# Layer 1's weights turned and quantised beside the expert blocks, its ternary feed-forward one unrolled stage, a collect step one chunk earlier

## The chip, the cores and the metric

The kernel runs on one core of a Trainium2 chip. The core has five engines that run their own instruction streams and meet only at semaphores: PE (TensorE, matmuls and transposes, writes PSUM), ACT (ScalarE), DVE (VectorE), POOL (GpSimd) and SP (SyncE, which issues DMAs). The metric is the device time of one execution in microseconds; lower is better.

## The reference

Two layers work on x of 32 batches, 100 rows, 256 columns (B, S, D). Each layer has a cross-attention over a context of 1444 rows per batch and a feed-forward part; each reads the normalised x and is added to x with a gain. Layer 0: masked attention, then a mixture of 16 experts (four per row, inner width 176) beside a shared expert (704). Layer 1: attention that keeps the 54 best scores of a row, then a feed-forward whose weights are quantised to three values.

```python
def ternary_quant(w):
    scale = jnp.mean(jnp.abs(w)) + EPS
    q = jnp.clip(jnp.round(w / scale), -1.0, 1.0) * scale
    return w + jax.lax.stop_gradient(q - w)
# layer 1, feed-forward: W_up, W_gate [1024, 256], W_down [256, 1024]
up = jnp.einsum('bsd,ed->bse', x, ternary_quant(W_up))
gate = jnp.einsum('bsd,ed->bse', x, ternary_quant(W_gate))
return jnp.einsum('bse,de->bsd', jax.nn.silu(up) * gate, ternary_quant(W_down))

x = x + tanh(g_xattn[0]) * L0_xattn(layernorm(x), ctx, mask)
x = x + tanh(g_ffn[0])   * L0_ffn(layernorm(x), ...)
x = x + tanh(g_xattn[1]) * L1_xattn(layernorm(x), W_qkv, W_o, ..., ctx, ctx, 54)
x = x + tanh(g_ffn[1])   * L1_ffn(layernorm(x), W_up, W_gate, W_down)
```

## The kernel before

The program is a row of stages, called from L3086 on, each a block of five engine streams that ends when all five have ended. x (XN) stays in SBUF. The stages that the change touches:

**share_and_route** (L1671) runs the shared expert over eight groups of four batches (400 rows), six chunks of 128 hidden columns each: PE makes a chunk's gate and up (hidden, L1920), ACT the silu (L2055) and a rounded copy HH, DVE the product and the remainder HL, PE projects a chunk that lies two back into two banks Y (project, L1933). Beside it, PE turns the next group's rows, and gate_logits (L1874) makes their router scores once ACT has signalled `plain`, the first thing that rows_high (L2003) does in chunk 1. A group's output leaves Y by collect (L2024, copies at L2031 and L2032), which ACT runs in chunk 2 of the next group; project of chunk 0 waits for it. The copies go into a tile that shares its memory with XT, so they first wait for the readers of XT.

**experts** (L2260) runs 115 blocks of 128 gathered rows. PE's order in a block: turn_rows of a block two ahead (L2322), gate_up of the next (L2330), turn_hidden (L2339), and down (L2348) of the block before. ACT scales an output (YO, L2386), copies the turned rows (XT, L2374) and makes the silu (L2379); DVE multiplies (L2419), copies the turned hidden (HT, L2425) and adds up a row weight (L2416). X, GU, H and Y have two PSUM banks each, all eight. SP loads each block's rows six blocks ahead (L2302), and two early context tiles for the stage after at blocks 20 and 30. place_outputs (L2394) runs on DVE in every second block from 10 on.

**attend_clipped** (L1192) is layer 1's attention for 32 batches. It loads W_qkv's queries and W_o, turns them on PE (L1399) and copies them on ACT (L1426) before its first batch.

**find_redo** (L1645) is a small block that counts rows whose choice of 54 could not be proved. **attention(1)** (L478) repeats them exactly behind a branch on that count; with these inputs it is skipped. **clear_moe_sems** (L88) is a block of its own that resets the semaphores that the stages share.

**feed_forward(1)** (L2427) has two blocks. The first normalises all rows (L2622), turns them (L2570), splits them (XH L2600, XL L2633) and loads the weights. The second sums the absolute weights (L2945), compares and combines (L2965, L2966), turns the ternary weights on PE (L2803, L2813) and copies them on ACT (L2906, L2911); then it runs eight groups of eight chunks as the shared expert does, two groups written out and three turns of a loop of two groups (over_groups, L2720): hidden (L2830), silu (L2929), the product (L3030), HL (L3001), project (L2850), collect on DVE (L3012), turn_out (L2860) in the last chunk of the next group, and update of x (L3023) behind it. SP stores four batches at a time (L2734).

## Time and profile before

| what | us |
|---|---|
| three runs: median (lowest, highest) | 1567.16 (1566.63, 1569.92) |
| the profiled execution, its own time | 1566.2 |
| its span, first to last instruction | 1564.5 |
| PE, DVE, ACT, POOL busy | 1386.9, 924.7, 685.4, 403.4 |
| mean granted clock of TensorE | 0.95 |

The span is 1.7 us shorter than the execution's own time, and the median is 1 us above that. PE is busy for 89% of the span. In the profile's forty slices PE is at 9 nearly everywhere; the low slices are the starts and ends of stages, one of them near slice 35, where its clock also falls. A row of the timeline gives a start, a duration, the engine, the line and, in brackets, how long the engine had been idle and what released it.

### The profile page before, as it was taken

The numbers are of one execution on the slowest core, as the hardware profiler recorded it, in microseconds if no ns is written. First come the engines' busy times: TensorE is split into PE (matmuls) and PEld (weight loads), VectorE is DVE, ScalarE is ACT, GpSimd is POOL, SyncE is SP. The second block draws the span as 40 slices with busy tenths as digits, with TensorE's granted clock in tenths as the row PEclk, the third lists the DMA queues.
The fourth block names the chain that finished last, engine by engine and source line by source line (L and its number), as shares of the span: only waits on it lengthen the run. The fifth ranks groups of instructions, "written<-read, shape, count | busy, mean of one in ns | idle before, by whom it ended". The sixth has DMA issues, their size and how long they took to land. (4 is left out here: it accounts for less than half of the span.)

```text
span 1564.5 us, 26888 instructions
## 1 busy us (share of the span) xinstructions
PE 1386.9 (89%) x8114; PEld 1114.1 (71%) x8114; DVE 924.7 (59%) x3109; ACT 685.4 (44%) x1463; POOL 403.4 (26%) x422
## 2 busy tenths in 40 slices
PE   4999948888897999999947999999999998539997
PEld 2666638888885777777635777878787787439997
DVE  4555435455543443233237888888888888465665
ACT  2444424444432444444334555555555654124443
POOL 3100024554550000000055435344444311100000
PEclk9999969999998999999968999999999999659999
DMA  5433142333342443333351333333333320200001
GB/s 142 130 101 95 57 141 80 91 106 90 87 135 77 149 147 109 112 109 110 96 180 45 133 101 138 103 138 106 131 113 112 121 77 1 83 0 8 25 21 31
DMA packets 101082, 149.87 MB, mean 96 GB/s; under 512 B 17305, under 2 KB 88586, under 8 KB 96842
## 3 DMA queue, kind: packets, MB, share of 16 engines
q1 hardware_dynamic: 84426, 120.97, 24.3%
q0 software_dynamic: 16512, 27.14, 6.2%
q8 instruction: 71, 1.16, 0.3%
q14 instruction: 73, 0.60, 0.1%
HBM read 111.08 MB, written 36.92 MB: 95 GB/s over the span
## 5 line engine op out<-in xcount | busy, mean ns | idle before, releaser
L1296 POOL DMA_INDIRECT a1c_GY<-rows_y,POS x128 | 145.4, 1136 | 333.5 <-POOLq L2265 296.6
L1383 PE MATMUL a1c_O<-a1c_PT,a1c_CR 128*128 128x100 f32 x1536 | 198.5, 274 | 0.0
L1383 PEld LDWEIGHTS a1c_O<-a1c_PT,a1c_CR 128*128 128x128 f32 x1536 | 187.6, 194 | 0.9 <-ACT a1c_PT L1426 0.8
L1341 PE MATMUL a1c_S<-a1c_T,a1c_Q 128*100 128x482 f32 (+1 forms) x384 | 162.2, 572 | 1.8 <-ACT a1c_Q L1426 1.0
L2335 PE MATMUL e_GU<-WG,e_XT 128*128 x460 | 157.5, 465 | 0.1
L1426 ACT ACTIVATE a1c_T<-a1c_ring 128x512 f32<-128x512 f32 x192 | 113.6, 598 | 90.7 <-PE a1c_ring L1365 90.0
L2419 DVE TENSOR_TENSOR e_HS<-e_HS,e_GU 128x176 f32<-128x176 f32 x115 | 38.9, 338 | 185.0 <-ACT e_HS L2379 185.0
L1308 POOL TENSOR_SCALAR a1c_sure<-a1c_left,a1c_fin,gains 100x1 f32<-100x1 f32 x32 | 61.2, 1911 | 266.7 <-DVE a1c_fin L1576 266.7
L1852 POOL DMA_INDIRECT rows_x<-m_XROW,POS x96 | 98.2, 1023 | 94.4 <-DVE m_XROW L2158 66.9
L1365 PE MATMUL a1c_ring<-ident,a1c_CR 128*128 128x128 f32 x768 | 117.2, 279 | 4.1 <-ACT a1c_XT L1426 3.3
L2352 PE MATMUL e_Y<-WD,e_HT 88*128 x460 | 118.3, 379 | 0.0
L1341 PEld LDWEIGHTS a1c_S<-a1c_T,a1c_Q 128*100 128x100 f32 x384 | 61.3, 166 | 78.3 <-issue 76.0
L1538 DVE TENSOR_TENSOR a1c_F<-a1c_SC 100x736 f32<-100x736 f32 x64 | 58.6, 917 | 72.8 <-ACT a1c_SC L1449 72.8
L1365 PEld LDWEIGHTS a1c_ring<-ident,a1c_CR 128*128 128x128 f32 x768 | 91.6, 149 | 9.0 <-issue 5.1
L2335 PEld LDWEIGHTS e_GU<-WG,e_XT 128*128 128x128 f32 x460 | 79.2, 192 | 25.8 <-issue 1.7
L2386 ACT ACTIVATE e_YO<-e_Y,e_weight 128x256 f32<-128x256 f32 x115 | 54.4, 473 | 87.9 <-PE e_Y L2352 87.9
L1443 ACT ACTIVATE a1c_EXPS<-a1c_SC,a1c_neg 100x1444 f32<-100x1444 f32 x32 | 48.0, 1499 | 92.5 <-DVE a1c_neg L1585 92.5
L2352 PEld LDWEIGHTS e_Y<-WD,e_HT 88*128 88x128 f32 x460 | 78.2, 190 | 6.4
L3030 DVE TENSOR_TENSOR f_HS<-f_HS,f_U 128x400 f32<-128x400 f32 x64 | 36.5, 571 | 70.1 <-ACT f_HS L2929 69.9
L1548 DVE MAX8 a1c_K<-a1c_F 100x8 f32<-100x46 f32 (+2 forms) x224 | 74.5, 334 | 0.0
L2929 ACT ACTIVATE f_HS<-f_G,f_half_s 128x400 f32<-128x400 f32 x64 | 38.0, 595 | 78.0 <-PE f_U L2830 78.0
L2379 ACT ACTIVATE e_HS<-e_GU 128x176 f32<-128x176 f32 x115 | 36.5, 317 | 80.4 <-PE e_GU L2335 80.4
(355 smaller groups left out, 3198.8 us busy)
## 6 DMA issues: line engine op xcount, KB each, us to landing
a1c_CR<-in_ctx_dram SPq DMA_DIRECT2D x32, 1408.0 KB
p_CR<-in_ctx_dram SPq DMA_DIRECT2D x128, 128.0 KB, 2.1
e_XR<-rows_x SPq DMA_DIRECT2D x115, 136.0 KB, 2.1
rows_y<-e_YO SPq DMA_DIRECT2D x115, 128.0 KB, 1.7
a1c_CR<-_ffn_expert_gate_up_dram SPq DMA_DIRECT2D x16, 352.0 KB
out_dram<-XN SPq DMA_DIRECT2D x8, 400.0 KB
a1c_CR<-n_L_ffn_expert_down_dram SPq DMA_DIRECT2D x16, 176.0 KB, 4.4
rows_x<-a1c_CR SPq DMA_DIRECT2D x1, 2176.0 KB, 9.7
```

Source lines behind the costliest of these rows:

```text
L1296: pool.indirect_dma_start(GY[b % FLY][0:S, k, :], None, rows_y, bass.IndirectOffsetOnAxis(POS[0:S, b * TOP_EXPERTS + k:b * TOP_EXPERTS + k ...
L1308: pool.tensor_scalar(sure[0:S, b:b + 1], left[0:S, b:b + 1], thr, gains[0:S, 1:2], ALU.is_le, ALU.mult).then_inc(pool_chain, 1)
L1341: last = pe.matmul(SP[n][0:S, 0:w], Q[:, k, :], T[:, k, c0:c0 + w], start=k == 0, stop=k == KD - 1)
L1365: last = pe.transpose(out_[:, c * P:(c + 1) * P], CR[b % NCR][:, c0 + c, k * P:(k + 1) * P], ident[:])
L1383: last = pe.matmul(OB[:, k * S:(k + 1) * S], CR[b % NCR][:, c, k * P:(k + 1) * P], PT[:, c, :], start=c == 0, stop=c == MC - 1)
L1426: act.activation(out_, ring_of(kind, b, n)[:, 0:cols_].rearrange("p (c s) -> p c s", c=out_.shape[1]), ACT.Copy, **how).then_inc(ring_free, 1)
L1538: return linked(dve.tensor_tensor(dst, src[0:S, 0:w], src[0:S, w:2 * w], ALU.max if n % 2 == 0 else ALU.min))
L1548: return linked(dve.max(K[b % 2][0:S, HF[2] + 8 * n:HF[2] + 8 * n + 8], src[0:S, at:at + w]))
L1852: pool.indirect_dma_start(rows_x, bass.IndirectOffsetOnAxis(POS[0:S, b * TOP_EXPERTS + k:b * TOP_EXPERTS + k + 1], 0), XROW[r % 3][0:S, i, ...
L2335: last = pe.matmul(GUP[i % 2][:, 0:2 * EI], XT[i % 2][:, k, :], WG[:, bass.ds(e, 1), k, :].rearrange("p a n -> p (a n)"), start=k == 0, st ...
L2352: last = pe.matmul(YP[i % 2][:, 0:D], HT[i % 2][0:EH, k, :], WD[0:EH, bass.ds(e, 1), k, :].rearrange("p a n -> p (a n)"), start=k == 0, st ...
L2386: act.activation(YO[j % NY][:], YP[j % 2][:, 0:D], ACT.Copy, scale=weight[:, j:j + 1]).then_inc(y_read, 1)
```

## The change

Layer 1's attention and feed-forward weights get tiles that live for the whole kernel (AW, TW, TD, tern_scale). They are loaded, summed, quantised, turned and copied inside experts, at given block numbers: loads at blocks 1 to 7, turning of W_qkv and W_o at 4 and 5, sums of absolutes at 12 to 17, one matmul for the totals at 19, the scales at 21, twelve quantising passes over half a weight at 22 to 33, and twelve turnings at 36 to 47. place_outputs moves to blocks from 50 on, the early context loads to 60 and 70. X and H get one PSUM bank each instead of two, and two spare banks take the turned weights. attend_clipped loses its weight work and takes over the count of find_redo. A clear_moe_sems block stands ahead of the guarded attention. feed_forward is one block of eight groups written out, in which the next group's rows are normalised, turned and split beside the chunks; collect is on ACT in chunk 1, turn_out in chunk 4. In share_and_route, collect runs in chunk 1, ahead of rows_high, into other memory. The diff, cut to its core; in the new feed_forward silu, project, the splits and the products are as before, with the ternary weights in TW and TD:

```diff
+TD = LATER[:, NT * 2 * KD * P:].rearrange("p (c d) -> p c d", c=NT)
+AW = keep("AW", [P, 2, KD, D])
+tern_scale = keep("tern_scale", [P, 8])
 picking = whole.enter_context(ExitStack())
 EH = EI // 2
...
-            dve.tensor_scalar(exact[0:S, :], sure[0:S, :], 0.0, None, ALU.not_equal)
-def find_redo():
...
+dve.wait_ge(chain, linked(dve.tensor_scalar(exact[0:S, :], sure[0:S, :], 0.0, None, ALU.is_equal)))
+dve.tensor_scalar(redo_gain[0:S, :], exact[0:S, :], gains[0:S, 1:2], None, ALU.mult)
+dve.tensor_reduce(count[0:S, 0:1], exact[0:S, :], AX.X, ALU.add).then_inc(counted, 1)
 dve.wait_ge(total_full, 1)
-dve.tensor_scalar(count[:, 1:2], total[:, :], 0.5, None, ALU.is_ge).then_inc(redo_step, 1)
-dve.wait_ge(redo_step, 3)
+dve.wait_ge(chain, linked(dve.tensor_scalar(count[:, 1:2], SP[0][:, 0:1], 0.5, None, ALU.is_ge)))
 dve.tensor_copy(any_redo[:], count[:, 1:2])
...
-YF = XT
+def YF(g, k):
+    if g == NG - 1:
+        return XT[:, k, :]
+    return (WG, WD)[k][:, E - 1, :, :].rearrange("p a b -> p (a b)")[:, 0:GT]
...
-if g + 2 < NG:
-    wait_filled(act, "l", g + 2)
-    act.wait_ge(x_low, g + 3)
-act.copy(YF[:, 0, :], Y_[0][:, 0:GT])
-act.copy(YF[:, 1, :], Y_[1][:, 0:GT]).then_inc(y_read, 1)
+act.copy(YF(g, 0), Y_[0][:, 0:GT])
+act.copy(YF(g, 1), Y_[1][:, 0:GT]).then_inc(y_read, 1)
...
-if c == 2 and g:
+if c == 1 and g:
     collect(g - 1)
 if c == 1 and g + 1 < NG:
     rows_high(g + 1)
...
-XTP, GUP, HTP, YP = ([bank(f"{n}{u}") for u in range(2)] for n in ("X", "GU", "H", "Y"))
+XTP, HTP = [bank("X")] * 2, [bank("H")] * 2
+spare = [bank("spare0"), bank("spare1")]
...
+AW_AT, SUM_AT, CUT_AT = 4, 12, 22
+TURN_AT = CUT_AT + 12 + 2
+    if AW_AT <= i < AW_AT + 2:
+        return i - AW_AT
+    if TURN_AT <= i < TURN_AT + NT + NT // 2:
+        return 2 + i - TURN_AT
+    return None
...
-if i in (20, 30):
-    b = i // 10 - 2
-    sp.wait_ge(iota_s, 3)
+if i == 1:
+    sp.dma_start(wraw[:, 0, :, :], W_qkv[0:D, :].rearrange("(c p) d -> p c d", p=P)).then_inc(wraw_in, 16)
+    sp.dma_start(wraw[:, 1, :, :], W_o.rearrange("(c p) d -> p c d", p=P)).then_inc(wraw_in, 16)
+if i in (3, 5):
+    sp.dma_start((RG, RU)[i // 2 - 1], (W_up, W_gate)[i // 2 - 1].rearrange("(c p) d -> p c d", p=P)).then_inc(raw_in, 16)
+if i == 7:
+    sp.dma_start(RD, W_down.rearrange("(k p) i -> p k i", p=P)).then_inc(raw_in, 16)
+if i in (60, 70):
+    b = (i - 60) // 10
+    sp.wait_ge(spare_full, 2 + NT + NT // 2)
+    sp.wait_ge(cleared, 2)
     load_context(sp, b, EARLY[b], ctx_early[b])
...
+pool.wait_ge(spare_full, 2 + NT + NT // 2)
 for c in EARLY:
-    pool.memset(c[:, MC - 1, :], 0.0).then_inc(iota_s, 1)
+    pool.memset(c[:, MC - 1, :], 0.0).then_inc(cleared, 1)
...
-if i >= 2:
-    pe.wait_ge(x_read, i - 1)
+if i >= 1:
+    pe.wait_ge(x_read, i)
...
-if i >= 2:
-    pe.wait_ge(h_read, i - 1)
+if i >= 1:
+    pe.wait_ge(h_read, i)
...
+def turn_weights(n):
+    if n >= 2:
+        pe.wait_ge(spare_free, n - 1)
+    out_ = spare[n % 2]
+    if n < 2:
+        pe.wait_ge(wraw_in, 32)
+        parts = [wraw[:, n, c, k * P:(k + 1) * P] for k in range(KD) for c in range(KD)]
+    elif n < 2 + NT:
+        pe.wait_ge(cut, 10)
+        parts = [raw[:, n - 2, k * P:(k + 1) * P] for raw in (RG, RU) for k in range(KD)]
+    else:
+        pe.wait_ge(cut, 12)
+        c0 = 2 * (n - 2 - NT)
+        parts = [RD[:, k, (c0 + i) * P:(c0 + i + 1) * P] for i in range(2) for k in range(KD)]
+    for at, part_ in enumerate(parts):
+        last = pe.transpose(out_[:, at * P:(at + 1) * P], part_, ident[:])
+    last.then_inc(spare_full, 1)
...
+if i == SUM_AT + 7:
+    pe.wait_ge(summed, 6)
+    pe.wait_ge(spare_free, 2)
+    pe.matmul(spare[0][:, 0:6], ones[:], part[:].rearrange("p m h -> p (m h)"), start=True, stop=True).then_inc(tot, 1)
+if turned_at(i) is not None:
+    turn_weights(turned_at(i))
...
+n = turned_at(i - 1)
+if n is not None:
+    act.wait_ge(spare_full, n + 1)
+    if n < 2:
+        act.copy(AW[:, n, :, :], spare[n % 2][:, :].rearrange("p (k d) -> p k d", k=KD)).then_inc(spare_free, 1)
+    elif n < 2 + NT:
+        act.copy(TW[:, n - 2, :, :], spare[n % 2][:, :].rearrange("p (m u) -> p m u", m=2 * KD)).then_inc(spare_free, 1)
+    else:
+        c = 2 * (n - 2 - NT)
+        act.copy(TD[:, c:c + 2, :], spare[n % 2][:, :].rearrange("p (c d) -> p c d", c=2)).then_inc(spare_free, 1)
...
+def half_of(m, h):
+    raw = (RG, RU, RD)[m]
+    return raw[:, h * NT // 2:(h + 1) * NT // 2, :].rearrange("p c d -> p (c d)") if m < 2 else raw[:, h, :]
...
+def quantise(n):
+    m, h = n // 4, n // 2 % 2
+    w = half_of(m, h)
+    if n:
+        dve.wait_ge(cut, n)
+    if n % 2 == 0:
+        dve.tensor_scalar(TM[:], w, half_s[:, 9 + m:10 + m], None, ALU.is_lt).then_inc(cut, 1)
+    else:
+        dve.scalar_tensor_tensor(out=w, in0=w, scalar=half_s[:, 6 + m:7 + m], in1=TM[:], op0=ALU.is_gt, op1=ALU.subtract).then_inc(cut, 1)
...
-    place_outputs((i - 10) // 2)
+if SUM_AT <= i < SUM_AT + 6:
+    m, h = (i - SUM_AT) // 2, (i - SUM_AT) % 2
+    dve.wait_ge(raw_in, 48)
+    dve.tensor_reduce(part[:, m, h:h + 1], half_of(m, h), AX.X, ALU.add, apply_absolute_value=True).then_inc(summed, 1)
+if i == SUM_AT + 9:
+    scale_of_weights()
+if CUT_AT <= i < CUT_AT + 12:
+    if i == CUT_AT:
+        dve.wait_ge(spare_full, 2)
+    quantise(i - CUT_AT)
+if i % 2 == 0 and 50 <= i < 50 + 2 * (B * TOP_EXPERTS // PIECE):
+    place_outputs((i - 50) // 2)
...
+def turn_rows(g, k):
+    pe.wait_ge(normal, g + 1)
+    if g:
+        pe.wait_ge(x_low, 2 * (g - 1) + k + 1)
+    if g >= 3:
+        pe.wait_ge(x_new, 2 * (g - 3) + k + 1)
+    for i in range(GB):
+        last = pe.transpose(ring[k][:, i * S:(i + 1) * S], XHAT[g % 2][0:S, i, k * P:(k + 1) * P], ident[0:S, 0:S])
+    last.then_inc(x_full, 1)
...
+def hidden(g, c):
+    i = NT * g + c
+    if c == 0:
+        pe.wait_ge(x_low, 2 * g + 2)
+    if i >= 2:
+        pe.wait_ge(mid, i - 1)
+    for m, bk in enumerate((G_[c % 2], U_[c % 2])):
...
+def turn_out(g, half):
+    pe.wait_ge(y_read, g + 1)
+    if g + 2 < NG:
+        pe.wait_ge(x_low, 2 * (g + 2) + half + 1)
+    if g:
+        pe.wait_ge(x_new, 2 * (g - 1) + half + 1)
+    for i in range(2):
+        for k in range(KD):
+            last = pe.transpose(ring[half][0:S, i * D + k * P:i * D + (k + 1) * P],
+                                YF[g % 2][:, k, (2 * half + i) * S:(2 * half + i + 1) * S], ident[:])
+    last.then_inc(o_full, 1)
...
+for k in range(KD):
+    turn_rows(0, k)
+for g in range(NG):
+    for c in range(NT):
+        hidden(g, c)
+        if c >= 2:
+            project(g, c - 2)
+        elif g:
+            project(g - 1, NT - 2 + c)
+        if c == 1 and g + 1 < NG:
+            for k in range(KD):
+                turn_rows(g + 1, k)
+        if c == 4 and g:
+            for half in range(2):
+                turn_out(g - 1, half)
+project(NG - 1, NT - 2)
+project(NG - 1, NT - 1)
+for half in range(2):
+    turn_out(NG - 1, half)
...
+def collect(g):
+    act.wait_ge(y_full, g + 1)
+    if g >= 2:
+        act.wait_ge(o_full, 2 * (g - 1))
+    act.copy(YF[g % 2][:, 0, :], Y_[0][:, 0:GT])
+    act.copy(YF[g % 2][:, 1, :], Y_[1][:, 0:GT]).then_inc(y_read, 1)
...
+if c == 1 and g:
+    collect(g - 1)
+if c == 1 and g + 1 < NG:
+    for k in range(KD):
+        rows_high(g + 1, k)
...
+def update(g, half):
+    dve.wait_ge(o_full, 2 * g + half + 1)
+    for i in range(2):
...
+        if i:
+            split_low(i - 1)
+        if c == 1 and g + 1 < NG:
+            for k in range(KD):
+                rows_low(g + 1, k)
+        if c == 3 and g + 2 < NG:
+            normalise(g + 2)
+        if c in (4, 5) and g:
+            update(g - 1, c - 4)
+split_low(NT * NG - 1)
+for half in range(2):
+    update(NG - 1, half)
...
 attend_clipped()
 early_use.close()
-find_redo()
+clear_moe_sems()
 attention(1, guard=any_redo[0:1, 0:1])
-feed_forward(1)
+feed_forward()
```

## Rows read from the trace of the kernel before

**Rows 1.** Busy time by stretch: PE, PEld, DVE, ACT, POOL, granted clock, DMA share, GB/s.
```profile
500.00:780.00 280.00, 279.34 (x1344) 206.53 (x1342) 100.45 (x511) 118.05 (x335) 0.00 (x0) 1.00 0.38 118
...
1360.00:1400.00 40.00, 13.01 (x58) 9.26 (x57) 31.82 (x48) 6.63 (x13) 0.00 (x0) 0.50 0.00 1
1442.50:1480.00 37.50, 37.50 (x216) 37.26 (x214) 23.07 (x47) 16.15 (x32) 0.00 (x0) 1.00 0.08 23
1402.00:1404.00 2.00, 2.00 (x15) 2.00 (x14) 0.00 (x0) 1.64 (x4) 0.00 (x0) 0.72 0.00 0
```

**Rows 2.** Timeline from feed_forward's first normalise to its third hidden chunk.
```profile
1350.81 1.38 DVE L2622 TENSOR_SCALAR f_XHAT<-XN,MV,RSTD 100x256 f32<-100x256 f32 x4 [1.16 <-POOL RSTD L3047]
...
1351.60 1.59 PE L2570 MATMUL f_G<-ident,f_XHAT 100*128 100x100 f32 x8 [7.97 <-DVE f_XHAT L2622]
...
1353.19 0.57 DVE L2633 TENSOR_TENSOR f_XL<-f_G,f_XH 128x400 fp32r<-128x400 f32 x1 [1.00 <-ACT f_XH L2600]
...
1388.39 2.35 DVE L2966 SCALAR_TENSOR_TENSOR f_RG<-f_RG,f_half_s,f_TM 128x2048 f32<-128x2048 f32 x1
...
1398.22 0.69 PE L2803 MATMUL f_G<-ident,f_RG 128*128 128x128 f32 x2 [12.16 <-DVE f_RD L2966]
...
1404.13 1.04 PE L2813 MATMUL f_G<-ident,f_RD 128*128 128x128 f32 x8
1405.01 1.04 PE L2813 MATMUL f_U<-ident,f_RD 128*128 128x128 f32 x8
...
1407.04 0.45 PE L2830 MATMUL f_G<-f_XH,f_WH 128*128 128x400 f32 x1 [0.99 <-ACT f_DH L2911]
...
1411.46 0.45 PE L2830 MATMUL f_G<-f_XH,f_WH 128*128 128x400 f32 x1 [1.26 <-DVE f_HS L3030]
```

**Rows 3.** DMA issues: tensor, bytes, median us from issue to landing.
```profile
f_RD<-in_L_ffn_W_down_dram SPq DMA_DIRECT2D x1, 1024.0 KB, 9.7
```

**Rows 4.** Timeline of experts, its start, and one block.
```profile
486.20 6.96 SPq L2302 DMA_DIRECT2D e_XR<-rows_x  x7
...
500.50 0.38 PE L2327 MATMUL e_X<-ident,e_XR 128*128 128x128 f32 x2
...
603.57 0.36 ACT L2374 COPY e_XT<-e_X 128x256 f32<-128x256 f32 x1
604.40 0.38 PE L2344 MATMUL e_H<-ident,e_HS 128*88 128x128 f32 x2
...
604.95 0.34 DVE L2419 TENSOR_TENSOR e_HS<-e_HS,e_GU 128x176 f32<-128x176 f32 x1 [1.73 <-ACT e_HS L2379]
605.21 0.41 DVE L2425 COPY e_HT<-e_H 88x256 f32<-88x256 f32 x1
...
605.49 0.38 PE L2327 MATMUL e_X<-ident,e_XR 128*128 128x128 f32 x2
```

**Rows 5.** Waits of PE in 240 to 480 us: total, times, longest.
```profile
PE m_Y L1939 <- ACT a1c_CR L2032: 13.2, 7, 1.9
```

**Rows 6.** Timeline of share_and_route, chunk 1 of a group.
```profile
301.94 0.87 ACT L2006 ACTIVATE m_XH<-a1c_CR 128x800 fp32r<-128x800 f32 x1
302.02 1.50 PE L1879 MATMUL m_R<-m_gwT,a1c_CR 128*100 128x17 f32 x16
```

**Rows 7.** Timeline of ACT at attend_clipped's start.
```profile
801.22 0.91 ACT L1426 ACTIVATE a1c_W<-a1c_ring 128x256 f32<-128x256 f32 x3
...
803.27 0.60 ACT L1426 ACTIVATE a1c_T<-a1c_ring 128x512 f32<-128x512 f32 x1 [0.53 <-PE a1c_ring L1365]
```

**Rows 8.** Waits of SP's queue, whole span.
```profile
SPq L89 <- PEq L89: 5.8, 2, 3.0
```

**Rows 9.** Chain of waits that ended last, in order of time, feed_forward's loop.
```profile
1442.07 0.87 PE f_Y L2860 x8
```

**Rows 10.** Timeline of DVE at feed_forward's end.
```profile
1553.24 1.66 DVE L3023 SCALAR_TENSOR_TENSOR XN<-f_Y,f_half_s,XN 100x256 f32 x4
...
1554.82 0.56 DVE L3001 TENSOR_TENSOR f_HL<-f_HS,f_HH 128x400 fp32r<-128x400 f32 x1
```

More of the change, by code:

```diff
@@ L713, in prep @@
                                     for k2 in range(KD):
-                                        for w, xx in ((WH, XTH), (WH, XTL), (WL, XTH)):
-                                            last = pe.matmul(QB[:, m * S:(m + 1) * S], w[:, 0, k2, m * P:(m + 1) * P], xx[:, k2, :],
-                                                             start=first, stop=k2 == KD - 1 and w is WL)
+                                        for xx in (XTH, XTL):
+                                            last = pe.matmul(QB[:, m * S:(m + 1) * S], AW[:, 0, k2, m * P:(m + 1) * P], xx[:, k2, :].bitcast(F32),
+                                                             start=first, stop=k2 == KD - 1 and xx is XTL)
                                             first = False
@@ L754, in project @@
                         for k in range(KD):
-                            for a, w in ((ATH, WH), (ATH, WL), (ATL, WH)):
-                                last = pe.matmul(PB[0:S, 0:D], a[:, k, :], w[:, 1, k, :], start=k == 0 and a is ATH and w is WH,
+                            for a in (ATH, ATL):
+                                last = pe.matmul(PB[0:S, 0:D], a[:, k, :].bitcast(F32), AW[:, 1, k, :], start=k == 0 and a is ATH,
                                                  stop=k == KD - 1 and a is ATL)
@@ L830, in _ @@
                 def _(act):
-                    if clipped:
-                        for n in range(4):
-                            act.wait_ge(w_full, n + 1)
-                            act.copy(WH[:, n // 2, n % 2, :], ring[2][:, 0:D]).then_inc(w_high, 1)
                     def high(r, n, put):
@@ L1248, in count_groups @@
                 def count_groups():
-                    for n in range(4):
-                        place["w", n, 0] = len(place)
                     for t in range(-2, B + 1):
@@ L1435, in _ @@
                     normalise(1)
-                    for n in range(4):
-                        empty("w", n, 0, W[:, n // 2, n % 2, :].rearrange("p (o d) -> p o d", o=1), D)
                     act.wait_ge(init, NCR - 1 + NSC)
@@ L2425, in _, with feed_forward @@
                             dve.tensor_copy(HT[j % 2][0:EH, :, :], HTP[j % 2][0:EH, 0:2 * P].rearrange("p (k s) -> p k s", k=2)).then_inc(h_read, 1)
-        def feed_forward(layer):
-            L = f"f{layer}_"
-            ternary = layer == 1
-            EJ = P // E
-            EC = EI // EJ
-            SCN = -(-SI // P)
-            if ternary:
-                passes = [[("t", c) for c in range(FI // P)]]
-            else:
-                every = [("e", c) for c in range(EC)]
-                passes = [every[n:n + 6] for n in range(0, EC, 6)] + [[("s", c) for c in range(SCN)]]
-            NCM = max(len(p) for p in passes)
-            assert all(len(p) % 2 == 0 for p in passes)
-            T = B * S
+        def feed_forward():
+            L = "f_"
             with ExitStack() as ctx:
@@ L2461, in feed_forward @@
-                RG, RU = sb("RG", [P, NCM, D]), sb("RU", [P, NCM, D])
-                RD = sb("RD", [P, KD, NCM * P])
-                RDO = None if ternary else sb("RDO", [P, KD, NCM * P])
-                GB_, UB_ = [bank("G0"), bank("G1")], [bank("U0"), bank("U1")]
-                YB = [[bank(f"Y{u}{k}") for k in range(KD)] for u in range(2)]
-                raw_in, w_full, zeroed = sem(L + "raw_in"), sem(L + "w_full"), None if ternary else sem(L + "zeroed")
-                groups = [0]
@@ L2501, in feed_forward @@
-                names = ("xhat", "turned", "high", "low", "plain", "logits", "read", "sink", "rstd", "eps", "gw_in", "gw_t",
-                         "gw_s", "chain", "exp1", "iota_s", "picked")
-                unused = ("plain", "logits", "read", "gw_in", "gw_t", "gw_s", "chain", "exp1", "iota_s", "picked") if ternary else ()
-                (xhat, turned, high, low, plain, logits, read, sink, rstd_done, eps_done, gw_in, gw_t, gw_s, chain,
-                 exp1, iota_s, picked) = (None if n in unused else sem(L + "n_" + n) for n in names)
@@ new lines, in feed_forward, with sig @@
+                numbers = iter(range(100))
+                def sig(name):
+                    return moe_sem(next(numbers))
+                XHAT = [sb(f"XHAT{u}", [P, GB, D]) for u in range(2)]
+                XH, XL = ([sb(f"{n}{u}", [P, KD, GT], F32R) for u in range(2)] for n in ("XH", "XL"))
+                HS = [sb(f"HS{u}", [P, GT]) for u in range(2)]
+                HH, HL = ([sb(f"{n}{u}", [P, GT], F32R) for u in range(2)] for n in ("HH", "HL"))
+                YF = [sb(f"YF{u}", [P, KD, GT]) for u in range(2)]
@@ new lines, in feed_forward @@
+                G_, U_, Y_, ring = ([bank(f"{n}{u}") for u in range(2)] for n in ("G", "U", "Y", "R"))
+                eps_done, rstd_done, normal, stored = sig("eps_done"), sig("rstd_done"), sig("normal"), sig("stored")
+                x_full, x_high, x_low, o_full, x_new = sig("x_full"), sig("x_high"), sig("x_low"), sig("o_full"), sig("x_new")
+                gu_full, silu, mid, h_high, h_low, down = sig("gu_full"), sig("silu"), sig("mid"), sig("h_high"), sig("h_low"), sig("down")
+                y_full, y_read = sig("y_full"), sig("y_read")
```

726 lines of the change are left out of this document (132 added, 594 removed).

## The prediction

> **What bounds the kernel now.** I read the profile in three steps. First the page's slices, to see where PE is not full: PE is the bound nearly everywhere, and the low slices are joints between stages. Then the busy time by stretch. In experts PE has 279.34 of 280 us while DVE has 100.45 and ACT 118.05: whatever is added to PE there lengthens the stage, and DVE and ACT have room. In the loop of the feed-forward PE has all of 37.50, DVE 23.07, ACT 16.15. In the head of that stage it is the other way round: between 1360 and 1400 PE is busy 13.01 of 40 us at a granted clock of 0.50, which is its lower level, and DVE 31.82 [rows 1]. So the end of the kernel has a stretch in which PE waits for DVE to quantise weights that depend on nothing that was computed before. Last the timeline of that head and the waits of PE elsewhere, to price each edit.
>
> The sum is made against the profiled execution, 1566.2 us; the median of the runs shown is 1 us higher.
>
> **1. Head of the feed-forward: the large term.** From the first normalise at 1350.81 to the first hidden matmul at 1407.04 pass 56.23 us [rows 2]. After the change the first group's rows are all that stands ahead of that matmul. Four normalisations took 1.38 and eight transposes of rows 1.59 at the half clock; then come the rounded copy of one half, which I take as half of ACT's 128x800 (0.87, [rows 6]), 0.45, and its remainder on DVE, 0.57 [rows 2]; with some 0.2 between engines that is 4.2. Saved: 56.2 - 4.2 = **-52.0**. It is the safest term, since the weight work is gone from this place altogether; its bounds are only those of the 4.2, say 3.5 (copies of the first half under the transposes of the second) to 6.
>
> What is late next is the clock. Before, PE came back at 1398.22 from 12.16 us of idleness, and transposed weights at the lower level until somewhere between 1402 and 1404, where the mean granted clock is 0.72; the hidden matmuls then began at full clock [rows 1, 2]. After the change the hidden matmuls themselves stand in that place, some 3 us after PE's first transposes. Two chunks took 4.42 us (1407.04 to 1411.46) with 1.26 of waiting, so 3.2 of work. If 4.5 us of them run at half speed, as the transposes of weights did, these do 2.25, and the remaining 0.9 follow at full clock: 5.4. **+1.0**, from 0 (clock up at once) to +3.2 (both chunks at half speed).
>
> **2. Loop of the feed-forward.** The rows of seven groups are now turned between chunks, on the bound engine: eight transposes at the half clock took 1.59, so 0.8 each at the full one, 7 x 0.8 = **+5.6**. turn_out stays, as eight transposes of 0.87 [rows 9], in another chunk. ACT gains per group two collect copies and two rounded copies of 128x400 (4 x 0.45 = 1.8 of some 18.8 us, where it is busy 8.1); DVE gains normalise 1.38 and two remainders 1.14, and loses the collect: against 11.5 busy that fits. I take 0 for both; they come together in chunks 1 to 5, and the cost without cover is a rival below. **Tail:** the last HL (0.56 at 1554.82) stood behind an update of 1.66 that started at 1553.24 [rows 10]; update is now three chunks earlier, so HL comes 1.6 sooner; the last two updates also go half by half, and the last store is half as large: together **-2.6** (bounds -1.6 to -3.5).
>
> **3. Experts: the price.** Fourteen turnings of four 128x128 transposes go into the PE stream of a stage where PE is full. Two sets of eight such transposes start 0.88 apart at the full clock, so four cost 0.44 [rows 2]; 14 x 0.44 = 6.2, and a matmul for the totals 0.15: **+6.3**. The lower bound is 5.5; nothing hides it.
> DVE's additions (six sums, a chain of scales, twelve passes) stand one in a block ahead of the product, where DVE idles 1.73 waiting for the silu [rows 4]. The longest whole-weight pass took 2.35 [rows 2], half of it 1.18: covered. ACT's copy of 128x512 (0.60 in [rows 7]) stands behind YO in a stream that is busy 118 of 280. Zero for both; without cover each of 19 pieces delays a block by up to its length, which is the rival. place_outputs and the two early context loads are moved later with thirty blocks of time left behind them; the loads now wait for POOL's clearing, and that for the last turning, with only their own queue behind them.
> SP: five more loads (0.5 MB at block 1, 1 MB at 3, 5 and 7) go ahead of row loads on its queue. The seven first issues start at 486.20 and take 6.96 us; a 1 MB load landed 9.7 us after its issue with two others in flight [rows 3]. Row 5 is read at 500.50 [rows 4], so with 2.5 MB ahead it still arrives, by perhaps 3 us. Zero, up to +3.
> One bank for X and for H: PE now waits for the copy of the block before. ACT's copy of X ends at 603.93 and PE turns the next rows at 605.49: 1.56 to spare. DVE's copy of H ends at 605.62; the next turn_hidden comes one period after 604.40 (42 blocks lie between 500.50 and 605.49, so 2.50), at 606.90: 1.28 to spare [rows 4]. Zero.
>
> **4. Collect one chunk earlier in share_and_route.** PE waits at project for collect's second copy seven times, 13.2 us, up to 1.9 each [rows 5]. That goes: collect follows the output directly. But collect now stands ahead of rows_high in ACT's order, and rows_high gives the signal that gate_logits waits for. Before, the router matmuls started at 302.02 right with the rounding at 301.94 [rows 6], unhindered. Now two copies (0.45 each) and their hops are in front: about 1.05 in each of the six groups that have both, 6.3. Net **-6.9**; bounds 0 (the wait only changes its place) and -13.2 (PE's waits for the copies elsewhere swallow it).
>
> **5. Head of attend_clipped.** ACT's weight copies run from 801.22, and the first useful copy of rows starts at 803.27 [rows 7]. Without them, and without PE's transposes between, the first starts about when the weights' first copy did: **-1.8** (0 to -3).
>
> **6. Joints.** find_redo's work moves into the stage before, which also saves a block's barrier; its arithmetic stays: -0.2. One more clear_moe_sems: the two that exist cost SP 5.8 us together, 3.0 the longest [rows 8], so +2.9. **+2.7** (+1 to +4).
>
> **Sum:** -52.0 + 1.0 + 5.6 - 2.6 + 6.3 - 6.9 - 1.8 + 2.7 = -47.7. From 1566.2 that is 1518.5 for an execution like the profiled one, and with the 1 us to the median 1519.5.
>
> **Rivals.**
> A. *The new feed-forward loop is bound by ACT or DVE.* In chunk 1 ACT has silu, a split, two collect copies and two rounded copies in a row, and silu of chunk 2 waits behind them; in chunks 3 to 5 DVE has normalise and two updates. If PE loses 1 to 2 us in each of seven groups, +7 to +14: 1526 to 1534. For it: four more ACT copies in one 2.2 us chunk. Against: DVE idles 14 and ACT 21 of 37.5 us, and PE has two chunks of hidden work before it needs the result [rows 1]. Chance 0.15.
> B. *The gains of share_and_route are eaten, or DVE's pieces spill over.* If gate_logits gives back all of 13.2: +6.9, 1526. If the 19 pieces of DVE in experts each cost half a microsecond: +9.5, 1529. For it: the idle 1.73 is what DVE has ahead of the product in an undisturbed block, and the piece plus a late row weight could pass it. Chance 0.17 together.
> C. *Slower: the single banks of X and H.* Transpose and copy of a block may then only alternate. It decides once a copy comes more than 1.28 us (H) or 1.56 (X) later than now, in every block, not only those with weight work; to cancel 47.7 us it has to cost 0.42 in each of 115 blocks. At 0.5 it is +57: 1576. Against: the two copies are held by nothing that changes in the 70 blocks without weight work. Chance 0.03.
> The Trainium skill (PSUM — Partial Sum Buffer, section on bank collisions) speaks for C: two engines may not be on one bank at a time, so accesses have to be guarded by bank and not by address. By that rule the double use of one bank makes C's alternation strict; the room in [rows 4] says that it costs nothing yet (1519.5), against the 1576 of C where it doesn't hold, and no run here shows a shared bank.
> D. *The change gives back less in the head*: the weights in SBUF are not there in time or the first hidden matmul waits for something else, for instance the guard's branch or POOL's reciprocal, which is on the path before and after alike. I see no row for it: 0.02, 1535 to 1567.
>
> **How the numbers follow.** The sum's own case has 0.63. Its terms' bounds, added as independent, give some 7 us either way: 1512 to 1526. A and B reach up to 1534. Below, the whole of 13.2 in share_and_route and a clock that rises at once give 1566.2 - 47.7 - 6.3 - 1.0 + 1 = 1512; with less in the tail and head of attention 1510. The range is 1510 to 1534. A change under 0.2% (3 us) can't be told from none here. Faster by more: everything but C and D, 0.95; same 0.02; slower 0.03.
>
> **What would show it.** Step 1: first normalise to first hidden matmul about 4 us, no PE clock of 0.50 for 40 us near the end. Step 2: PE busy for all of a stretch in the middle of the loop, a group in 19.5 us instead of 18.8. Step 3: a block in 22 to 35 still 2.50, in 36 to 47 2.94; no wait of PE for the copies of X or H. Step 4: no wait at project for collect, a new one of about 1 us, six times, at gate_logits for the rounding's signal. Step 6: SP waits 8.7 in three clears. The forecast is wrong if the middle of experts is longer than by 6.3, or the loop's groups by more than 0.8 each.

## The result and the profile after

The changed kernel took a median of 1519.8 us in four runs (1514.85 to 1524.7); the kernel before, beside it, 1567.83. The ratio is 0.9694, with a 95% interval of 0.9673 to 0.9716: 3.1% faster, 48.0 us by the medians, where 47.7 had been forecast. The profiled execution was the longest of the four (1524.7, span 1522.9), so its stages are read with those of the experiments beside them.

The table cuts each span at the same events of the timeline: the first transpose of share_and_route, its last update of x, the first turning of rows in experts, its last output, the last update of the attention, the first normalise of the feed-forward, and its first hidden matmul. A joint is the time between two stages. "Others" is the median over the profiled executions of the changed kernel and of those experiments on it, without the last two versions, that leave the stage as it is (six to ten executions).

| stretch | before | after | others | change, after (others) |
|---|---|---|---|---|
| up to share_and_route | 211.3 | 211.9 | 211.5 | +0.6 (+0.2) |
| share_and_route | 270.8 | 263.4 | 263.6 | -7.4 (-7.2) |
| joint to experts | 6.2 | 6.4 | 6.3 | +0.2 (+0.1) |
| experts | 291.5 | 300.7 | 298.0 | +9.2 (+6.5) |
| attend_clipped, with its joint | 561.9 | 563.8 | 563.5 | +1.9 (+1.6) |
| joint to the feed-forward | 9.1 | 10.9 | 11.1 | +1.8 (+2.0) |
| first normalise to first hidden matmul | 56.2 | 4.2 | 4.2 | -52.0 (-52.0) |
| from there to the end | 157.4 | 161.7 | 161.7 | +4.2 (+4.2) |

The column of others sums to -44.6; the medians of the runs differ by 48.0. The 3 us between them are within what executions of one kernel differ by here (1514.85 to 1524.7 for the changed one).

The timeline of the new feed-forward's head:

```profile
1357.02 1.38 DVE L2637 TENSOR_SCALAR f_XHAT<-XN,MV,RSTD 100x256 f32<-100x256 f32 x4 [1.16 <-POOL RSTD L2684]
...
1358.45 1.59 PE L2534 MATMUL f_R<-ident,f_XHAT 100*128 100x100 f32 x8 [10.79 <-DVE f_XHAT L2637]
...
1361.25 0.70 PE L2546 MATMUL f_G<-f_XH,LATER 128*128 128x400 f32 x1 [1.20 <-DVE f_XL L2642]
...
1366.83 0.43 PE L2546 MATMUL f_G<-f_XH,LATER 128*128 128x400 f32 x1
```

Against [rows 2], 4.23 us instead of 56.23 lie between the first normalise and the first hidden matmul. The matmul of 128x400 takes 0.70 here, 0.45 there: the granted clock is 0.50 here until about 1365.5. The third chunk starts 5.58 us after the first (4.42 before), and in that time lies the next group's first turning, too.

The busy time by stretch, columns as in [rows 1]:

```profile
541.00:578.00 37.00, 37.00 (x180) 27.52 (x179) 22.72 (x75) 15.78 (x45) 0.00 (x0) 1.00 0.37 111
582.00:614.00 32.00, 32.00 (x177) 24.97 (x176) 8.14 (x45) 17.77 (x44) 0.00 (x0) 1.00 0.32 95
1449.34:1487.46 38.12, 38.12 (x225) 37.93 (x224) 23.37 (x49) 19.16 (x41) 0.00 (x0) 1.00 0.08 23
```

The first is experts while DVE quantises: PE is busy 37.00 of 37.00, so DVE's passes delay nothing. The second has the turnings: still full, and a block takes 2.93 there (turning of rows at 582.37 and 585.30) instead of 2.49. The third is a stretch of the feed-forward's loop, and PE is full there, too. Its turnings of outputs mark the groups: they start at 1449.18 and 1487.46, two groups apart, so 19.14 a group, and the next one at 1505.90, after 18.44, in the one stretch without a turning of rows. The turning costs 0.70 a group, seven times some 4.9. Before, two turnings of outputs stood 18.39 apart (1441.91 and 1460.30), with PE as full [rows 1].

The waits of PE in share_and_route (total, times, longest), and the timeline of one group around chunk 1:

```profile
PE m_R L1826 <- DVE AW L2087: 9.3, 6, 2.2
PE m_R L1867 <- DVE m_LG L2051: 5.1, 7, 0.7
```

```profile
301.14 0.49 ACT L1981 COPY WG<-m_Y 128x400 f32<-128x400 f32 x1 [0.17 <-PE m_Y L1894]
301.21 1.49 PEld L1834 LDWEIGHTS m_R<-m_gwT,a1c_CR 128*100 128x100 f32 x16 [0.44 <-ACTq L1958]
301.22 1.59 PE L1834 MATMUL m_R<-m_gwT,a1c_CR 128*100 128x17 f32 x16
301.53 0.50 ACT L1982 COPY WD<-m_Y 128x400 f32<-128x400 f32 x1
301.91 0.88 ACT L1959 ACTIVATE m_XH<-a1c_CR 128x800 fp32r<-128x800 f32 x1
...
306.92 0.22 DVE L2051 COPY m_LG<-m_R 100x68 f32<-100x68 f32 x1
...
307.20 0.52 PE L1867 MATMUL m_R<-ident,a1c_CR 88*128 88x88 f32 x4 [0.73 <-DVE m_LG L2051]
```

The 13.2 us of [rows 5] are gone and a wait of 5.1 us in seven has come. It isn't the one that was expected. gate_logits (L1834) starts at 301.22, while collect's two copies (L1981, L1982), which stand ahead of its signal in ACT's order, run until 302.03. The signal (L1958) does hold it a little: PE's weight load waits for it, and gate_logits starts 0.45 us after the start of the last matmul ahead of it, where it was 0.18 before. That is 0.27 in each of six groups, 1.6 in all, too short to appear among the waits of PE. What waits longer is turn_expert (L1867), for DVE's copy of the logits (L2051); that wait was there before, too, but only once and for 0.7.

The head of attend_clipped, PE's timeline and the busy time by stretch (columns as in [rows 1], the granted clock third from the end):

```profile
791.26 2.82 PE L1340 MATMUL a1c_ring<-ident,a1c_CR 128*128 128x128 f32 x12 [9.42 <-POOL a1c_SC L1292]
804.27 2.82 PE L1340 MATMUL a1c_ring<-ident,a1c_CR 128*128 128x128 f32 x12 [10.20 <-ACT a1c_T L1398]
...
808.01 2.03 PE L1348 MATMUL a1c_ring<-a1c_XT,AW 128*128 128x100 f32 x8 [0.58 <-ACT a1c_XT L1398]
810.56 7.76 PE L1316 MATMUL a1c_S<-a1c_T,a1c_Q 128*100 128x482 f32 x12 [0.52 <-ACT a1c_Q L1398]
```

```profile
804.00:807.00 3.00, 2.73 (x13) 2.73 (x14) 0.92 (x2) 2.39 (x5) 2.18 (x3) 0.50 0.98 280
810.00:814.00 4.00, 3.48 (x6) 1.39 (x6) 0.00 (x0) 0.43 (x1) 3.08 (x4) 0.50 0.44 114
816.00:818.00 2.00, 2.00 (x6) 0.81 (x5) 0.00 (x0) 0.56 (x1) 0.00 (x0) 1.00 0.00 0
```

Twelve of the first 24 pieces of context are now turned at 791.26, with 10 us of idle PE ahead of the rest (804.27), as PE no longer turns weights there. Then queries take 2.03 us and the first scores 7.76, at a clock of 0.50 until about 816. Before, at the same places, they took less, at 1.00:

```profile
802.11 4.58 PE L1365 MATMUL a1c_ring<-ident,a1c_CR 128*128 128x128 f32 x24
...
807.66 1.14 PE L1373 MATMUL a1c_ring<-a1c_XT,a1c_W 128*128 128x100 f32 x8 [0.79 <-ACT a1c_XT L1426]
809.31 5.09 PE L1341 MATMUL a1c_S<-a1c_T,a1c_Q 128*100 128x482 f32 x12 [0.52 <-ACT a1c_Q L1426]
```

Experts ended at 779.85 before and 782.35 after: the first scores end 34.6 us after that in the one (809.31 + 5.09) and 36.0 in the other (810.56 + 7.76).

### The profile page after: what moved, and what is told of

Same layout as the page of the kernel before. It is cut to its first block and busy times, and to the rows that moved or that the text cites. A ratio compares the mean times of both kernels' runs of the same rounds, so it can differ in the third digit from the quotient of the medians.

```text
span 1522.9 us, 26575 instructions
## 1 busy us (share of the span) xinstructions
PE 1384.5 (91%) x8114; PEld 1112.2 (73%) x8114; DVE 914.9 (60%) x3102; ACT 690.9 (45%) x1477; POOL 402.7 (26%) x422
## 5 line engine op out<-in xcount | busy, mean ns | idle before, releaser
L2617 ACT ACTIVATE f_HS<-f_G,tern_scale 128x400 f32<-128x400 f32 x64 | 38.1, 595 | 76.7 <-PE f_U L2546 76.7
L387 DVE TENSOR_REDUCE p_neg<-p_S 100x1 f32<-100x512 f32 x32 | 22.1, 692 | 83.4 <-PE p_S L297 83.4
```

## The experiments

**One bank each, alone.** The kernel before with the two shared banks and nothing else:

```diff
-XTP, GUP, HTP, YP = ([bank(f"{n}{u}") for u in range(2)] for n in ("X", "GU", "H", "Y"))
+GUP, YP = ([bank(f"{n}{u}") for u in range(2)] for n in ("GU", "Y"))
+XTP, HTP = [bank("X")] * 2, [bank("H")] * 2
...
-if i >= 2:
-    pe.wait_ge(x_read, i - 1)
+if i >= 1:
+    pe.wait_ge(x_read, i)
... (h_read in turn_hidden alike)
```

> The kernel before, with one PSUM bank each for X and H in experts and the waits that go with it, nothing else. Theory (the copies have 1.28 and 1.56 us to spare): the stage's period stays 2.49, the whole kernel is within 1 us of before, with at most a few tenths at the first blocks, where rows are turned back to back. Rival C (a shared bank makes transposes and copies alternate at a cost in each block): waits of PE for the copies of X or H in every block, at 0.5 us each +57 us.

Measured: ratio to the kernel before 1.0004 (0.9989 to 1.0019); experts 292.0 us instead of 291.5; behind the start no wait of PE in the stage at all. (In the changed kernel PE waits once for the copy of X, 0.6 us at the second turning.) The half microsecond is the start (fourth turning 7.67 after the first, 7.19 before). Rival C is out, and the room of 1.28 us is enough. The waits are needed here because both blocks now write the same columns of the bank; by this run they cost nothing while the copy comes in time. The Trainium skill (PSUM — Partial Sum Buffer, section PSUM bank collisions raise a hardware error) has the rule to guard PSUM by bank, or by bank and quadrant, and not by address; by it they would be needed with columns of their own as well.

**Collect back in chunk 2.** Only the place in ACT's order is undone:

```diff
-if c == 1 and g:
+if c == 2 and g:
     collect(g - 1)
```

> The changed kernel with collect of share_and_route back in chunk 2, its memory and its dropped waits as changed. Theory 1 (the gain of 7.4 us in that stage comes from the place in ACT's order): PE's waits for collect at project come back, about 13 us in 7, those of turn_expert for the copy of the logits fall from 5.1 to about 0.7, and the stage is 7 us longer (263.4 to about 270.8). Theory 2 (it comes from the dropped waits on readers of XT): the stage stays at 263 to 265.

PE's waits in the stage:

```profile
PE m_Y L1894 <- ACT WD L1982: 13.2, 7, 1.9
PE m_R L1867 <- DVE m_LG L2051: 0.7, 1, 0.7
```

The stage took 272.3, 8.9 more than the changed kernel; the median was 1527.39, ratio 0.9724 (0.9708 to 0.9741). The same 13.2 in 7 as in [rows 5]: the gain of this part is the place, and the dropped waits on the readers of XT give nothing. The stage is even 1.5 us longer than before (270.8): the starts of gate_logits lie 30.2 or 31.8 us apart in both versions, and the longer step comes twice here and once there; why is open.

**The choice of experts one chunk earlier.** DVE copies the logits right behind the remainder of the rows, not after the next product:

```diff
-if c == 2 and more:
+if c == 1 and more:
     indexed = best(g + 1)
```

> The changed kernel with DVE's copy of the next group's logits and the choice of the best moved from chunk 2 to chunk 1 of share_and_route. Theory (turn_expert waits for that copy, because it frees the bank that the turning takes, and this is where a part of the gain went): the seven waits of 0.7, 5.1 us, vanish and the stage gets 4 to 5 us shorter. Rival (DVE's other work, 1.5 us of choosing ahead of the next product, is late in its turn): waits of PE for the product or the remainder appear instead, and the stage stays within 1 us.

```profile
PE m_R L1826 <- DVE AW L2087: 11.0, 6, 3.0
```

The copy of the logits starts 2.52 us after gate_logits instead of 5.70, the wait for it is no longer among the stage's waits, and the stage takes 258.3, 5.2 less than the changed kernel (median 1517.0; ratio 0.9665, 0.9635 to 0.9695). A part comes back at another place: PE's turning of rows (L1826) waits 11.0 where it was 9.3.

**The weight loads six blocks later.** Loads at blocks 7, 9, 11 and 13, all that follows from them six blocks later:

```diff
-if i == 1:
+if i == 7:
     sp.dma_start(wraw[:, 0, :, :], ...)
...
-AW_AT, SUM_AT, CUT_AT = 4, 12, 22
+AW_AT, SUM_AT, CUT_AT = 10, 18, 28
```

> The changed kernel with the five weight loads of experts, and all that follows from them, six blocks later (loads at blocks 7 to 13, turnings at 10, 11 and from 42). Theory (the loads ahead of the first row loads make rows 2 and 3 late, and PE, waiting, stays longer at the lower clock): from the first to the fifth turning of rows 9.7 us as in the kernel before, instead of 12.1, and the stage 2 to 2.5 us shorter. Rival (the start is slow for another reason, as the single banks): unchanged within 0.5 us.

The fifth turning came 9.82 us after the first, as expected, but the stage took 298.8, no less than the 298.0 of the others (median 1519.31, ratio 0.9678, 0.9662 to 0.9694). With the loads early, collect_late has 9.94 too: the 12.1 of the changed kernel's profiled execution are that execution's, and the theory built on them falls. What sets it apart is the clock: it reached 1.00 only 10.05 us after the first turning, and after 4.6 to 7.2 us in the other eight executions with early loads.

**PE kept at work in the attention's head.** Sixty matmuls of the identity into an idle bank behind the first three turnings; then the same with 42; and, without any added work, PE made to wait so that it turns all 24 pieces in a row:

```diff
+if t == -2 and n == 2:
+    for _ in range(60):
+        pe.matmul(PB[:, 0:P], ident[:], ident[:], start=True, stop=True)
```

```diff
 pe.wait_ge(init, NCR - 1)
+pe.wait_ge(xhat, 2)
```

> The changed kernel with sixty 128x128 matmuls of the identity into a bank that is not yet used, on PE behind the first three context turnings of attend_clipped, where PE idles 10 us. They compute nothing. Theory (without the weights' turning, half of the first context is turned early, PE then waits, and queries and scores of the first batch run at the lower clock): the granted clock is 1.00 in those scores, the eight query matmuls take 1.1 instead of 2.0 and the twelve score matmuls 5.1 instead of 7.8, the stage is 3 to 4 us shorter. Rival (the scores are late for another reason, as the context loads on the DMA queues): the same length within 0.5 us.

> As the run with sixty matmuls of the identity in the idle head of attend_clipped, with 42. Sixty took 13.9 us where 10.2 were free and so held the next turning back by 3.3 us (25.25 instead of 21.9 us after the end of experts). Theory: 42 end in time, the turning starts at 22, the clock is up all the same, and the stage takes about 558.5 us, 3.3 less than with sixty and 5 less than without. Rival (something else than PE is late there, so that an earlier turning gives nothing): 561 to 562.

> The changed kernel with PE made to wait in attend_clipped until the second batch's rows are normalised, so that it turns all 24 pieces of context in a row, as it did before the change, and none early. No work is added or taken away. Theory (what costs there is the clock: early turning leaves PE too little to do just ahead of the first queries): the granted clock reaches 1.00 some 25 to 27 us after the end of experts, not 31 to 35; the first scores end earlier although their turning starts later, and the stage takes 561 to 562 us, in place of the 563.3 to 564.4 of most executions. Rival (the early turning is a gain in itself): the stage is 2 to 3 us longer, by the twelve turnings that are no longer early.

The timeline of the run with 24 turnings in a row, and its clock from 800 to 808:

```profile
799.44 4.74 PE L1340 MATMUL a1c_ring<-ident,a1c_CR 128*128 128x128 f32 x24 [22.05 <-ACT a1c_XHAT L1405]
...
805.16 1.14 PE L1348 MATMUL a1c_ring<-a1c_XT,AW 128*128 128x100 f32 x8 [0.79 <-ACT a1c_XT L1399]
806.81 5.09 PE L1316 MATMUL a1c_S<-a1c_T,a1c_Q 128*100 128x482 f32 x12 [0.52 <-ACT a1c_Q L1399]
```

```profile
800.00:803.00 3.00, 3.00 (x16) 3.00 (x15) 1.03 (x2) 1.79 (x3) 2.31 (x3) 0.50 0.99 305
803.00:805.00 2.00, 1.36 (x11) 1.17 (x9) 1.33 (x5) 1.81 (x4) 1.14 (x2) 0.89 0.92 333
805.00:808.00 3.00, 2.33 (x11) 1.55 (x12) 0.16 (x1) 0.53 (x2) 2.18 (x3) 1.00 0.66 176
```

Queries 1.14, scores 5.09, the clock at 1.00 from about 26 us after the end of experts (777.90): the first scores end 34.0 us after it, 2.0 earlier than in the changed kernel, although the turning starts later. The stage takes 561.5. The time of the whole kernel can't show 2 us (median 1520.73), and the length of the stage in one execution can't either, as it is 559.2 to 564.4 where its head is the changed kernel's. What shows it is the place of the difference. In all fourteen profiled executions, of both kernels and every experiment, 526.8 to 528.0 us lie between the end of the first scores and the end of the stage, so its length is settled by then. And in the six executions with the changed head it follows the last rise of the clock ahead of the end of those scores: a rise 25.5 us after the end of experts (in the run with the loads later) goes with scores that end at 32.5 and a stage of 559.2; 31.1 (in that with matmuls ahead of the feed-forward) with 34.7 and 561.5; 33.1 to 34.3 (the other four) with 35.9 to 36.4 and 563.3 to 564.4. So the clock is the cause: with all 24 turnings in a row the upper level comes before the queries; with half of them early and PE idle in between, it came behind them in five executions of six.

With sixty matmuls the scores run at the upper clock too, but the matmuls end 3.3 us late, and the stage takes 561.8 (median 1521.2). With 42 the turning starts in time (the trace lists each of these matmuls twice):

```profile
791.27 10.15 PE L1390 MATMUL a1c_P<-ident 128*128 128x128 f32 x84
801.67 1.63 PE L1340 MATMUL a1c_ring<-ident,a1c_CR 128*128 128x128 f32 x12 [0.25 <-ACT a1c_T L1401]
...
805.98 6.78 PE L1316 MATMUL a1c_S<-a1c_T,a1c_Q 128*100 128x482 f32 x12 [0.52 <-ACT a1c_Q L1401]
```

```profile
805.00:807.00 2.00, 1.48 (x7) 0.81 (x6) 1.37 (x5) 0.43 (x1) 1.01 (x2) 0.80 0.97 348
807.00:809.00 2.00, 2.00 (x3) 0.60 (x3) 0.16 (x1) 0.00 (x0) 1.48 (x3) 0.50 0.78 188
```

The turning's second half takes 1.63 instead of 2.82, but in the scores the clock is back at 0.50 for some 3 us, and they take 6.78. The stage is 560.1 (median 1517.73), between theory (558.5) and rival (561 to 562). That it can be 558.3 the last version but one, below, shows, in which after the same 42 the clock stayed at 1.00:

```profile
806.85 5.09 PE L1316 MATMUL a1c_S<-a1c_T,a1c_Q 128*100 128x482 f32 x12 [0.52 <-ACT a1c_Q L1401]
```

In the last version, again with the same 42, it fell for 3.4 us as here, and the stage took 560.2. Why it falls there in two executions of three is open.

**PE kept at work ahead of the feed-forward.** Twelve such matmuls in the block that resets semaphores, fourteen ahead of the first turning of rows, five behind it.

```diff
+for _ in range(14):
+    pe.matmul(Y_[1][:, 0:P], ident[:], ident[:], start=True, stop=True)
 for k in range(KD):
     turn_rows(0, k)
+for _ in range(5):
+    pe.matmul(Y_[1][:, 0:P], ident[:], ident[:], start=True, stop=True)
```

> The changed kernel with idle PE kept at work ahead of the feed-forward: twelve matmuls of the identity in the block that resets semaphores, fourteen ahead of the first turning of rows, five behind it. Theory (the first two chunks run at the lower clock): first hidden matmul to the third chunk 4.0 to 4.6 us instead of 5.6, so 1 to 1.6 us off the end, if the wait for the table of silu (1.28 us) doesn't take its place. Rival (the clock falls again in the gaps, or the added matmuls themselves are late): no change or up to 1 us longer.

```profile
1343.74 4.09 PE L103 MATMUL warm_bank<-ident 128*128 128x128 f32 x23
...
1353.36 5.00 PE L2582 MATMUL f_Y<-ident 128*128 128x128 f32 x28 [5.54 <-PEq L527]
...
1358.20 0.85 PE L2544 MATMUL f_R<-ident,f_XHAT 100*128 100x100 f32 x8
...
1360.39 0.45 PE L2556 MATMUL f_G<-f_XH,LATER 128*128 128x400 f32 x1 [0.20 <-DVE f_XL L2656]
```

From the first hidden matmul on, 159.7 us instead of 161.7, and the third chunk starts 3.66 us after the first instead of 5.58: the clock is worth 2 us there. But the fourteen took 5.00, and rows that were ready at 1356.1 were turned at 1358.20; the head took 5.68 instead of 4.23, and the joint, with twelve more in its block, 13.6 instead of 11.1. By the stages a net loss of 2.0 (median 1522.71): the rival, and by more than it had put. Both terms of the loss are the added matmuls, too many of them.

**Semaphores of its own for the feed-forward.** No reset block:

```diff
-    return moe_sem(next(numbers))
+    return sem(f"ff_{next(numbers)}")
...
 early_use.close()
-clear_moe_sems()
```

> The changed kernel with semaphores of its own for feed_forward and without the added block that resets the shared ones. Theory (the joint got longer by that block alone): from the last update of the attention to the first normalise 9.1 minus 0.2 for the dropped count block, 8 to 9 us, instead of 10.9; the kernel is 2.0 to 2.9 us shorter. Rival (the joint waits for something else, as the branch over the guarded attention): under 0.5 us.

The waits of SP for the reset blocks, after and here:

```profile
SPq L89 <- PEq L89: 8.5, 3, 3.0
```

```profile
SPq L89 <- PEq L89: 5.8, 2, 3.0
```

The joint is 8.35 us instead of 11.1: the block cost 2.7, and dropping find_redo saved 0.7 (9.08 before). The median was 1518.06, ratio 0.9687 (0.9667 to 0.9706), an interval that overlaps that of the changed kernel: the 2.7 are read from the joint.

**Together.** First the choice, the later loads, the sixty matmuls and those of the feed-forward:

> The changed kernel with the choice moved to chunk 1, the weight loads six blocks later, the matmuls of the identity in the idle heads of attend_clipped and feed_forward. If each theory holds: 4.5 + 2.3 + 3.5 + 1.3 = about 11.5 us under the changed kernel, near 1508. If only the moved loads and the attention's head hold: 6 us, near 1514.

It measured 1519.79 (ratio 0.9704, 0.9677 to 0.9732), no better than the changed kernel. By stages: share 259.4, as it should; experts 299.9, the later loads giving nothing; attention 561.9, with its matmuls late; joint and head 12.9 and 6.7, worse by 4.3, of which the rest (159.8) returned 1.9. Three of the four had been sized from theories that fell, or with too many matmuls.

Then the choice, the own semaphores, the 42, and seven and three matmuls in the feed-forward's head:

> The changed kernel with the choice of experts in chunk 1, with semaphores of its own in feed_forward instead of the added reset, with 42 matmuls of the identity in attend_clipped's head, and seven and three of them ahead of and behind the first turning of rows in feed_forward. By the stages measured so far: share 258.3, experts 298, attention 558.5, joint 8.4, feed-forward's head 4.3 and the rest 160.5: a span near 1506, 1508 with what lies around it, some 12 us under the changed kernel. If the attention's head gives nothing: 1512.

1506.26 (1505.2 to 1513.18), ratio 0.9606 (0.9588 to 0.9625), against 0.9694 of the changed kernel: some 13 us under it, and the fastest here. Attention 558.3, joint 8.3, head 4.5, rest 159.8. Its profiled execution was its slowest (experts 301.5). To that stage went the last run, which has the loads later again and five matmuls ahead of the first turning:

> The run before last's best version, with the weight loads of experts six blocks later and five matmuls of the identity on PE ahead of its first turning. In that version's profiled execution experts took 301.5 us from the first turning to the last output, where 297.6 to 298.4 is common: the granted clock fell back to 0.50 for some 4 us, 12 us after the start, with 2.5 MB of weights in flight. Theory (the stage's spread is the clock at its start, and row loads that come late behind the weight loads): the clock reaches 1.00 by 4 us after the first turning and stays, the stage takes 296 to 298, and the median is 0 to 3 us under the version before, 1503 to 1506. Rival (the spread has another source): a stage of 299 or more, and no gain.

It was 1512.41 (ratio 0.9637, 0.9617 to 0.9658), experts 300.3: the rival. PE's rows in the blocks where the loads now are:

```profile
499.06 0.38 PE L2311 MATMUL e_X<-ident,e_XR 128*128 128x128 f32 x2
...
502.02 0.44 PE L2311 MATMUL e_X<-ident,e_XR 128*128 128x128 f32 x2 [0.30 <-DMA e_XR<-rows_x]
...
505.24 0.38 PE L2311 MATMUL e_X<-ident,e_XR 128*128 128x128 f32 x2
...
508.17 0.44 PE L2311 MATMUL e_X<-ident,e_XR 128*128 128x128 f32 x2 [0.28 <-DMA e_XR<-rows_x]
```

Blocks of 2.96, 3.22 and 2.93 us stand there, ahead of any turning of weights, where 2.49 is the rule; two end with a wait for a block's rows, 0.30 and 0.28; between the tenth and the 25th turning the three versions with late loads take 38.8 to 40.6 us, the others 37.5, and 0.9 of the difference is the two turnings of weights that then lie there. Late loads make the stage longer, if anything. A likely reason, not tested, is that in the middle of the stage they meet a PE that is full, and at its start one that is still at the lower clock. With early loads all nine executions take 274.7 to 275.3 us from the tenth turning on, and their spread, 297.6 to 301.5, is made in the stretch ahead of it, 22.5 to 26.5 us. In the two longest the clock is at 0.50 longer there: it rose late in the changed kernel's profiled execution, as said, and in that of the version before it fell again for 3.4 us, 11.85 us after the first turning. Why it does so in some executions stays open.

## Why the prediction held, and where it didn't

- **Head of the feed-forward**, -52.0: right to the tenth, 4.23 us against 4.2. **The clock behind it**, +1.0: the two first chunks took 4.95 us (first to third, 5.58, less 0.63 for the turning in between), where 5.4 had been put and 4.42 was before, so +0.5. The term is this small only because a wait of 1.26 is gone that the 4.42 had: against full clock, 3.66 with the turning in the run of added matmuls, it is 1.9.
- **Loop and tail**, +5.6 and -2.6: with the clock's share +4.0 in sum, measured +4.2. The parts fit less well than the sum. A turning of rows cost 0.70 and not 0.8, some 4.9 in all. The tail, from the last hidden matmul's start to the end, went from 13.4 to 10.5 us, -2.9, but 0.8 of that is a turning of outputs that only moved ahead into the loop. About 1 us of the +4.2 is in neither. The 18.8 us that the prediction takes for a group are half of a window of 37.5, not a group. No wait for ACT or DVE in the loop; rival A is out.
- **Experts**, +6.3: the others show +6.5. The pieces of DVE are covered, as PE's full stretch shows; the start costs more in some executions, by a clock that rises later, as in the profiled one (+9.2).
- **Collect**, -6.9: measured -7.2, but the step behind it failed. The prediction let collect's two copies delay the signal to gate_logits by 1.05 us, six times. The signal doesn't wait for the copies' ends, and PE loses 0.27 there, 1.6 in all instead of 6.3. The larger part is given back at turn_expert, 5.1 us instead of 0.7, which waits for DVE to read the logits out of a bank: with the earlier project PE reaches that place sooner than DVE does. 13.2 less 4.4 less 1.6 is 7.2, what the stage shows. That two misplaced prices came to 6.0, near the 6.3 put, is chance; the run with the earlier choice, in which the wait at turn_expert is gone, shows the place.
- **Head of attend_clipped**, -1.8: wrong, +1.6. The step that failed was "the first starts about when the weights' first copy did". It does: from the end of experts the first copy of context comes after 21.3 us instead of 23.4. But what follows runs at the lower clock, and the prediction, which had priced the clock in the feed-forward, put it at nothing here. With the weights' transposes gone PE works ahead, idles 10 us, and the rise comes during the first scores. Where the clock rose in time by itself (the run with the loads later), the stage was 2.6 us shorter than before, so the early start can give what was forecast, and the clock took it away. This is the one term that left its bounds (0 to -3).
- **Joints**, +2.7: measured +2.0. The reset block cost 2.7, as put (2.9); the dropped block saved 0.7 and not 0.2.

The sum of the terms was 47.7, that of the stages 45 to 42, and the medians say 48.0: the agreement to a fraction of a microsecond is luck, the sign and the size are not.

## What to carry to other kernels

Work that depends on no earlier result belongs beside a stage in which its engine idles; its price there is what it adds to the bound engine, here 6.5 us for 52. A removed instruction can have done a second service, here that it held other work together: look at the granted clock behind it, and not only at who waited for it. And when a wait is removed, look for the next reader on the same engine that now arrives too soon: DVE's copy of the logits had always been that late (5.62 us after gate_logits' start before, 5.70 after), and had cost 0.7 us in all.

## What was not expected of the hardware

- A semaphore increment of its own in ACT's order went out before the copies ahead of it had ended: gate_logits started at 301.22, the copies ended at 302.03. The Trainium skill (PSUM — Partial Sum Buffer, section Engine vs sequencer instructions) says that an increment on a separate instruction is no sign that the work ahead of it has ended; the trace agrees. It is why a delay put at 1.05 us was 0.27.
- Ten microseconds of idle time in which PE is given work of no use (42 matmuls) brought the attention's stage from 563.5 to 560.1, 558.3 and 560.2, and holding PE back from useful early work brought it to 561.5. With the head as changed and nothing added, the clock's rise in this place wandered from 25.5 to 34.3 us after the end of experts, and the stage with it from 559.2 to 564.4.
